# Eight copies of the M and decay rows in DRAM for the gated first attention: who reads which copy

## The chip, the cores and the metric

One core of a Trainium2 chip runs the whole program. The metric is the device time of one execution in microseconds. Before the change it is 1867.33 us, the median of three runs (1865.33 to 1870.69).

## The reference

Two layers, each an attention block and a feed-forward block, are added to a residual x of 8 sequences, 512 tokens and 256 features. The change touches only the first attention block, an mLSTM over 4 heads of 64 features. Cut to what matters:

```python
ig = gate_in @ igate_kernel + igate_bias          # gate_in = [q, k, v], one value per head and token
fg = gate_in @ fgate_kernel + fgate_bias
cs = cumsum(log_sigmoid(fg))
log_D = causal(cs[i] - cs[j]) + ig[j]
D = exp(log_D - max_j(log_D))
C = (q @ k.T) / sqrt(64) * D
h = (C / (max(|sum_j C|, exp(-max_j log_D)) + 1e-6)) @ v
x = x + tanh(g_xattn[0]) * layernorm_per_head(h) * outnorm_scale
```

After it come a ternary feed-forward, a 16-head softmax attention and a mixture of eight experts, which the change leaves alone.

## The kernel before

The program is a row of blocks; at the end of each block all engines meet, and none starts the next before all have finished. Two blocks matter here.

**The gates block** (`_gates`, from line 678). The gate values of all heads and sequences lie in tiles of 128 partitions by 512 tokens: head h has its eight sequences on partitions 32h to 32h+7. VectorE makes a = ig - cs and its running maximum M (line 794), ScalarE makes the decay exp(M of the chunk's start - M) (line 767). SyncE then stores both to DRAM: four DMAs for M, one for each head (line 723), and four for the decay (line 726), each of eight partitions by 2 KB. The DRAM tensors are `M_rows` and `decay_rows`, each laid out as head, sequence, token (lines 302 and 303). SyncE's last act in the block is to wait until all eight stores have landed (line 727).

**The mLSTM block** (`mlstm_phase`, from line 349). The work is 16 units: unit n is sequence b = n // 2 and the pair of heads c = n % 2. A unit takes the pair's two rows of M, spread over all 128 partitions (`load_m`, line 352: 128 x 2 x 512 floats, 512 KB, a source with step 0 over the partitions), and the pair's two decay rows, one on partitions 0 to 63 and one on 64 to 127 (`load_f`, line 357: two DMAs of 128 KB). Buffers are double, by n % 2. Once for each sequence the rows of k are loaded as well (`load_kn`, line 306, 512 KB).

- SyncE's queue is written out by hand, lines 363 to 377: M of units 0 and 1, decay of units 0 and 1, then k rows of sequence 2; then for each n from 2 on: at even n a wait until k of two sequences before is used (`kw_done`, line 372) and its k rows; a wait until ScalarE has read the old M (`d_exp`, line 374) and M of unit n; a wait until the old decay is used (`st_done`, line 376) and the decay of unit n.
- GpSimd masks M above the diagonal (`mask`, line 452, the instruction of line 457), when M has landed. In the profile the M tile has the name `gate_raw_weights`, whose space it uses.
- ScalarE makes D from it (`decay`, line 477, eight instructions of line 484), copies the centred v (line 493), the output (`copy_o`, line 496) and the squares (line 508).
- VectorE runs, for each unit n (lines 607 to 623): `weigh(n)` (line 566, scores times D), `states(n+1)` (lines 552 and 554), `q_decayed(n+2)` (line 535, which waits for the decay rows of unit n+2), and then at even n `normalize` and `normalizer` of earlier sequences (lines 574 to 600), at odd n `variance` (lines 584 to 587) and `k_weighted` (line 543).
- TensorE runs scores, products with the state, new state, centred v and the product with v (lines 434 to 446).

Of the kernel before, what the change touches and what calls it, by code (L numbers as in the profile page):

```python
# [7 lines left out]
F32 = mybir.dt.float32  # L8
# [7 lines left out]
P = 128  # L16
B, S, D = 8, 512, 256
# [3 lines left out]
H0, HD = 4, 64  # L21
# [8 lines left out]
ROUND = 12582912.0  # L30
LOWEST = -3.0e38
HUGE = 1.0e30

class Steps:
# [250 lines left out]
HP = H0 // 2  # L286
# [3 lines left out]
def mlstm_phase(nc, k, d, bw, ctxT, gi):  # L290
# [3 lines left out]
    with ctx:  # L294
# [4 lines left out]
        centre = sb("centre", [P, P])  # L299
        kn = sb("k_rows", [P, 2, NT, D])  # L300
        vc = sb("v_centred_and_ones", [P, 2, NT, H0, VW])
        m_d = nc.dram_tensor("M_rows", (H0, B, S), F32, kind="Internal").ap()
        f_d = nc.dram_tensor("decay_rows", (H0, B, S), F32, kind="Internal").ap()
        kn_in = [sem("k_rows_in0"), sem("k_rows_in1")]

        def load_kn(sp, b):
            src = d["ctx"][S * b:S * (b + 1), :].rearrange("(j p) e -> p j e", p=P)
            sp.dma_start(kn[:, b % 2, :, :], src).then_inc(kn_in[b % 2], 16)
# [18 lines left out]
        mb = gi.space[:, 0, :].rearrange("p (u r s) -> p u r s", u=2, r=2)  # L327
        dt = gi.space[:, 1, :].rearrange("p (u r s) -> p u r s", u=2, r=2)
        fb = sb("decay", [P, 2, S])
# [12 lines left out]
        m_in, f_in = [sem("m_in0"), sem("m_in1")], [sem("f_in0"), sem("f_in1")]  # L342
# [6 lines left out]
        with nc.Block() as block:  # L349
            @block.sync  # L350
            def _(sp):
                def load_m(n):
                    b, c, u = n // HP, n % HP, n % 2
                    src = m_d[HP * c:HP * c + 2, b:b + 1, :].rearrange("r a s -> a r s").broadcast_to([P, 2, S])
                    sp.dma_start(mb[:, u, :, :], src).then_inc(m_in[u], 16)

                def load_f(n):
                    b, c, u = n // HP, n % HP, n % 2
                    for r in range(2):
                        sp.dma_start(fb[HD * r:HD * (r + 1), u, :],  # L360
                                     f_d[HP * c + r, b:b + 1, :].broadcast_to([HD, S])).then_inc(f_in[u], 16)

                for n in range(2):
                    load_m(n)
                for n in range(2):
                    load_f(n)
                sp.wait_ge(kw_done, 1)
                load_kn(sp, 2)
                for n in range(2, NU):
                    b = n // HP + 2  # L370
                    if n % HP == 0 and b < B:
                        sp.wait_ge(kw_done, b - 1)
                        load_kn(sp, b)
                    sp.wait_ge(d_exp, n - 1)
                    load_m(n)
                    sp.wait_ge(st_done, n - 1)
                    load_f(n)
# [71 lines left out]
            def _(pool):  # L449
                huge = pool.to_reg(HUGE)  # L450

# [226 lines left out]
def _gates(nc, k, d, ctx, acol, enm, wcol, m_d, f_d, scale_row, early_loads, constants, bw, ctxT, gi):  # L678

    def sb(name, shape, dt=F32):
        return ctx.enter_context(nc.sbuf_tensor(f"gate_{name}", shape, dt))

    def sem(name):
        return ctx.enter_context(nc.semaphore(f"gate_{name}"))
# [10 lines left out]
    a = sb("a", [P, S])  # L696
    m = sb("M", [P, S])
    r = sb("neg_max", [P, S])
    f = sb("decay", [P, S])
# [8 lines left out]
    gates_done, moved, spread, turned = sem("gates_done"), sem("moved"), sem("spread"), sem("turned")  # L708
    load_ternary, add_up, quantize = _ternary_weights(nc, k, d, ctx, bw, gi)
    with nc.Block() as block:  # L710
        @block.sync
        def _(sp):
            sp.dma_start(bias[:], d["gate_bias"]).then_inc(bias_in, 16)
            sp.dma_start(scale_in[:], d["outnorm_scale"].rearrange("(a n) -> a n", a=1).broadcast_to([P, D])).then_inc(scale_loaded, 16)
            load_ternary(sp)
            early_loads(sp)
            sp.wait_ge(v_step, 3)
            sp.wait_ge(blank, 2)
            for h in range(H0):
                sp.dma_start(lfi[32 * h:32 * h + B, :], lf[32 * h + B:32 * h + 2 * B, :]).then_inc(moved, 16)  # L720
            sp.wait_ge(v_step, 6)
            for h in range(H0):
                sp.dma_start(m_d[h], m[32 * h:32 * h + B, :]).then_inc(spread, 16)
            sp.wait_ge(a_step, 4)
            for h in range(H0):
                sp.dma_start(f_d[h], f[32 * h:32 * h + B, :]).then_inc(spread, 16)
            sp.wait_ge(spread, 32 * H0)

        @block.gpsimd
# [1839 lines left out]
def build(nc, d, phases="abcd"):  # L2569
    with ExitStack() as ctx:  # L2570
        k = Core(nc, ctx)
        load_phase(nc, k, d)
        with ExitStack() as bctx:
            bw = BitnetWeights(nc, bctx)
            with nc.sbuf_tensor("ctxT", [P, DC, B * S], F32) as ctxT, ExitStack() as gctx:

                gi = GateInputs(nc, gctx)

                def first_loads(sp):
                    gi.load_kernels(sp, d)  # L2580
                    for b in range(2, B):
                        load_x(sp, k, d, b)
                    sp.dma_start(ctxT[:], d["ctxT"].rearrange("(c p) n -> p c n", p=P)).then_inc(k.ctx_in, 16)
                    gi.load_weights(sp, d)

                if "a" in phases:
                    norm_phase(nc, k, "n0", loads=first_loads, products=gi.stream_products(k))
                    mlstm_phase(nc, k, d, bw, ctxT, gi)
            if "b" in phases:
                bitnet_phase(nc, k, d, bw)  # L2590
# [60 lines left out]
```

## Time and profile before

| what | value |
|---|---|
| median of three runs | 1867.33 us (1865.33 to 1870.69) |
| the profiled execution | 1868.19 us |
| its span, first to last instruction | 1866.5 us |
| mean granted TensorE clock | 0.935 |
| PE, DVE, ACT, POOL busy | 88%, 68%, 51%, 49% of the span |

The profile is of one execution. The span is the stretch from its first instruction to its last; 1.7 us of the execution lie outside it. PE is TensorE's matmuls, PEld its weight loads, DVE VectorE, ACT ScalarE, POOL GpSimd, SP SyncE; SPq is the DMA queue that SyncE issues to. The granted clock is a share of 2.4 GHz. "Idle before" is the time in which an engine stood just ahead of an instruction, and the arrow names what ended it. Under a DMA view, a share of the DMA engines is the mean over the core's sixteen, and packets of under 512 B are in this stretch the writes that tell a semaphore that a DMA engine has finished its part.

### The profile page before, as it was taken

What the parts mean: (1) busy time and instruction counts of PE and PEld (TensorE: products, weight loads), DVE (VectorE), ACT (ScalarE), POOL (GpSimd) and SP (SyncE); (2) the same over time, 40 slices, a digit from 0 to 9 for tenths busy, and PEclk for the clock granted to TensorE, in tenths of its full rate; (3) what the DMA queues carried; (4) which work ended last, traced back from release to release, by engine and by line L of the source; (5) the groups of instructions that cost most, each with busy time, mean ns of one, the idle gap of its engine ahead of it and who ended that gap; (6) DMA issues with size and microseconds to landing.
All of it is one profiled execution on the core that took longest, in us unless ns stands there. A gap on an engine that the chain in (4) does not pass through costs nothing. (4 is left out here: it accounts for less than half of the span.)

```text
span 1866.5 us, 33538 instructions
## 1 busy us (share of the span) xinstructions
PE 1644.2 (88%) x10234; PEld 1303.6 (70%) x10251; DVE 1268.9 (68%) x2848; ACT 945.9 (51%) x2069; POOL 907.7 (49%) x1044
## 2 busy tenths in 40 slices
PE   5576829999969999999999999999999939999990
PEld 3376827777747778777777777777777727888870
DVE  5556866666657787887878888887888763443435
ACT  2243436666646666666666666666666622222210
POOL 2022334444336665676775766767667551222220
PEclk9687669999989999999999999999999968999995
DMA  6365224444452222222331322313322052222218
GB/s 235 87 136 104 56 93 156 164 146 161 154 169 79 75 86 74 73 80 87 97 97 52 97 86 83 97 54 105 93 82 74 24 161 64 72 68 69 72 56 273
DMA packets 115904, 190.83 MB, mean 102 GB/s; under 512 B 13312, under 2 KB 57472, under 8 KB 113472
## 3 DMA queue, kind: packets, MB, share of 16 engines
q1 hardware_dynamic: 104496, 167.29, 29.4%
q0 software_dynamic: 6480, 17.74, 2.6%
q10 hardware_dynamic: 4800, 4.20, 0.7%
q8 instruction: 68, 1.11, 0.2%
q14 instruction: 60, 0.49, 0.1%
HBM read 130.22 MB, written 58.89 MB: 101 GB/s over the span
## 5 line engine op out<-in xcount | busy, mean ns | idle before, releaser
L1871 POOL TENSOR_SCALAR xnT<-xnT,at_inverse_sums 128x512 f32<-128x512 f32 x512 | 346.8, 691 | 297.2 <-DVE at_inverse_sums L1738 296.3
L1522 PE MATMUL at_turned<-ident,xnT 128*128 128x128 f32 x2048 | 272.8, 274 | 2.5 <-POOL xnT L1871 1.9
L1522 PEld LDWEIGHTS at_turned<-ident,xnT 128*128 128x128 f32 x2048 | 236.3, 140 | 51.2 <-POOL xnT L1871 18.5
L1669 ACT ACTIVATE xnT<-at_scores_b,at_neg_max 128x512 f32<-128x512 f32 x256 | 176.6, 690 | 184.2 <-DVE at_neg_max L1744 182.5
L1744 DVE TENSOR_REDUCE at_neg_max<-at_scores_b 128x1 f32<-128x512 f32 x256 | 175.1, 684 | 20.7 <-PE at_scores_b L1514 18.8
L1669 ACT ACTIVATE xnT<-at_scores_a,at_neg_max 128x512 f32<-128x512 f32 x256 | 175.4, 685 | 0.1
L1744 DVE TENSOR_REDUCE at_neg_max<-at_scores_a 128x1 f32<-128x512 f32 x256 | 174.4, 681 | 0.2 <-PE at_scores_a L1514 0.2
L2387 POOL DMA_INDIRECT expert_result<-ex_y,ex_result_numbers x71 | 67.8, 955 | 216.5 <-DVE ex_result_numbers L2493 163.5
L1885 POOL TENSOR_TENSOR at_k_lo_twice<-at_k_raw,at_k_hi_twice 128x512 fp32r<-128x512 f32 x128 | 161.0, 1280 | 3.0 <-POOL rt_rows L2110 2.3
L2468 ACT ACTIVATE ex_hidden<-ex_h_psum 128x512 f32<-128x512 f32 x71 | 42.4, 597 | 206.1 <-PE ex_h_psum L2418 206.1
L1545 PE MATMUL at_out<-at_w,at_o_T 128*128 128x256 f32 x512 | 134.5, 385 | 8.3 <-DVE x_res L1759 7.6
L2434 PE MATMUL ex_y_psum<-route_w,ex_hidden_T 128*128 x568 | 134.4, 379 | 0.9 <-DVE ex_hidden_T L2483 0.9
L1751 DVE COPY xnT<-at_turned 128x512 f32<-128x512 f32 x128 | 86.6, 676 | 65.3 <-PE at_turned L1522 65.3
L1513 PE MATMUL at_scores_b<-at_k_hi_twice,at_q_stack 128*128 128x512 f32 x256 | 124.9, 488 | 2.7 <-DVE at_q_stack L1731 2.7
L1535 PE MATMUL at_out<-at_probs_T,at_v 128*64 128x256 f32 x1024 | 117.6, 382 | 1.7 <-DVE x_res L1759 1.7
L1535 PE MATMUL at_out<-xnT,at_v 128*64 128x256 f32 x1024 | 117.6, 382 | 0.0
L1751 DVE COPY at_probs_T<-at_turned 128x512 f32<-128x512 f32 x128 | 86.5, 676 | 45.4 <-PE at_turned L1522 45.4
L1677 ACT ACTIVATE xnT<-at_turned 128x512 f32<-128x512 f32 x128 | 76.4, 597 | 70.2 <-PE at_turned L1522 70.1
L2434 PEld LDWEIGHTS ex_y_psum<-route_w,ex_hidden_T 128*128 128x128 f32 x568 | 102.4, 190 | 12.2 <-issue 1.1
L2478 DVE TENSOR_TENSOR ex_rows_T_lo<-ex_rows_turned,ex_rows_T_hi 128x256 fp32r<-128x256 f32 x71 | 30.1, 425 | 112.9 <-ACT ex_rows_T_hi L2461 112.9
L1759 DVE SCALAR_TENSOR_TENSOR x_res<-at_out,tanh_gates,x_res 128x512 f32<-128x512 f32 x128 | 95.3, 745 | 15.8 <-PE at_out L1545 14.2
L1677 ACT ACTIVATE at_probs_T<-at_turned 128x512 f32<-128x512 f32 x128 | 76.4, 597 | 51.5 <-PE at_turned L1522 51.5
(305 smaller groups left out, 3820.4 us busy)
## 6 DMA issues: line engine op xcount, KB each, us to landing
at_k_raw<-k_rows SPq DMA_DIRECT2D x256, 128.0 KB
v_rows<-bn_v_out SPq DMA_DIRECT2D x32, 512.0 KB, 2.8
k_rows<-bn_k_out SPq DMA_DIRECT2D x32, 512.0 KB, 2.9
at_w_q<-wq_halves SPq DMA_DIRECT2D x64, 256.0 KB, 2.9
at_v<-v_rows SPq DMA_DIRECT2D x16, 1024.0 KB, 5.0
ex_rows<-expert_in SPq DMA_DIRECT2D x72, 128.5 KB, 2.1
gate_raw_weights<-M_rows SPq DMA_DIRECT2D x16, 512.0 KB, 6.4
x_res<-in_x SPq DMA_DIRECT2D x8, 512.0 KB, 5.1
```

The source lines that it names most:

```text
L1513: pe.matmul(bank[:], qs[:, u, hd, q], kh[:, u, hd, :], start=True, stop=False)
L1522: last = pe.transpose(tp[hd][:, j, :], pr[:, m, hd, j * P:(j + 1) * P], k.ident[:])
L1535: last = pe.matmul(op[HALVES[hd], g * 2 * P:(g + 1) * 2 * P], v[:, p // GP_, j, at:at + HD], pT[p % 2][:, g, hd, j, :], start=(j == 0), st ...
L1545: last = pe.matmul(op[:, t * D:(t + 1) * D], oT[:, (2 * g + t) * P:(2 * g + t + 1) * P], w0[:, p, :], start=True, stop=True)
L1669: act.activation(pr[:, m, hd, :], bank[:], ACT.Exp, bias=nmax[:, m, hd:hd + 1], accum_out=sums[:, m, hd:hd + 1]).then_inc(exped, 1)
L1677: act.activation(pT[u][:, m // 2, 0, :, at], tp[0][:], ACT.Copy).then_inc(a_copied, 1)
L1744: dve.tensor_reduce(nmax[:, m, hd:hd + 1], bank[:], AX.X, ALU.max, negate=True).then_inc(maxed, 1)
L1751: dve.tensor_copy(pT[u][:, m // 2, 1, :, at], tp[1][:]).then_inc(b_copied, 1)
L1759: dve.scalar_tensor_tensor(out=xs, in0=op[:].rearrange("p (t e) -> p t e", t=2), scalar=k.tg[:, 2:3], in1=xs, op0=ALU.mult, op1=ALU.add).t ...
L1871: pool.tensor_scalar(pr[:, m, hd, :], pr[:, m, hd, :], rinv[:, m, hd:hd + 1], 1.0, ALU.mult, ALU.mult).then_inc(normed, 1)
L1885: last = pool.tensor_tensor(kl[:, u, hd, :], kr[:, u, hd, :], kh[:, u, hd, :].bitcast(F32), ALU.subtract)
L2434: last = pe.matmul(yp[u][:], hT[:, u, f, :], ro.w2[:, bass.ds(e, 1), f, :], start=(f == 0), stop=(f == FC - 1))
```

## The change

The two DRAM tensors get a leading dimension of eight copies, and their rows are laid out so that the two rows of one unit lie side by side. The stores write each row eight times from the same partition. A unit's M load reads copy i for partitions 16i to 16i+15, with both rows as one run of 4 KB. Each of the two decay loads reads copy i for eight partitions. The first loads are issued in the order M 0, decay 0, M 1, decay 1.

```diff
+COPIES = 8
...
-        m_d = nc.dram_tensor("M_rows", (H0, B, S), F32, kind="Internal").ap()
-        f_d = nc.dram_tensor("decay_rows", (H0, B, S), F32, kind="Internal").ap()
+        m_d = nc.dram_tensor("M_rows", (COPIES, H0 // HP, B, HP, S), F32, kind="Internal").ap()
+        f_d = nc.dram_tensor("decay_rows", (COPIES, H0 // HP, B, HP, S), F32, kind="Internal").ap()
...
-                    src = m_d[HP * c:HP * c + 2, b:b + 1, :].rearrange("r a s -> a r s").broadcast_to([P, 2, S])
-                    sp.dma_start(mb[:, u, :, :], src).then_inc(m_in[u], 16)
+                    src = m_d[:, c, b, :, :].rearrange("i r s -> i (r s)").unsqueeze(1).broadcast_to([COPIES, P // COPIES, 2 * S])
+                    sp.dma_start(mb[:, u, :, :].rearrange("p r s -> p (r s)"), src).then_inc(m_in[u], 16)
...
-                        sp.dma_start(fb[HD * r:HD * (r + 1), u, :],
-                                     f_d[HP * c + r, b:b + 1, :].broadcast_to([HD, S])).then_inc(f_in[u], 16)
+                        src = f_d[:, c, b, r, :].unsqueeze(1).broadcast_to([COPIES, HD // COPIES, S])
+                        sp.dma_start(fb[HD * r:HD * (r + 1), u, :], src).then_inc(f_in[u], 16)
 
                 for n in range(2):
                     load_m(n)
-                for n in range(2):
                     load_f(n)
...
-                sp.dma_start(m_d[h], m[32 * h:32 * h + B, :]).then_inc(spread, 16)
+                sp.dma_start(m_d[:, h // HP, :, h % HP, :].rearrange("i b s -> b i s"),
+                             m[32 * h:32 * h + B, :].unsqueeze(1).broadcast_to([B, COPIES, S])).then_inc(spread, 16)
             sp.wait_ge(a_step, 4)
             for h in range(H0):
-                sp.dma_start(f_d[h], f[32 * h:32 * h + B, :]).then_inc(spread, 16)
+                sp.dma_start(f_d[:, h // HP, :, h % HP, :].rearrange("i b s -> b i s"),
+                             f[32 * h:32 * h + B, :].unsqueeze(1).broadcast_to([B, COPIES, S])).then_inc(spread, 16)
```

## Rows read from the trace of the kernel before

**Rows 1.** Waits between 65 and 225 us: us in total, times, longest.
```profile
POOL gate_raw_weights L457 <- DMA gate_raw_weights<-M_rows: 103.4, 14, 39.1
DVE ml_q_decayed L535 <- DMA ml_decay<-decay_rows: 43.5, 9, 10.1
```

**Rows 2.** Stretches: length, busy us (instructions) by engine, TensorE's clock, DMA share, GB/s.
```profile
20.00:40.00 20.00, 18.19 (x72) 10.20 (x71) 16.87 (x68) 6.51 (x12) 5.77 (x5) 1.00 0.95 367
...
80.00:85.00 5.00, 4.08 (x24) 3.60 (x24) 1.11 (x2) 0.00 (x0) 0.00 (x0) 0.50 0.68 119
...
150.00:155.00 5.00, 1.27 (x18) 1.01 (x17) 0.00 (x0) 0.00 (x0) 1.09 (x1) 0.91 1.01 127
...
185.00:190.00 5.00, 5.00 (x59) 4.86 (x58) 4.86 (x10) 3.56 (x10) 2.90 (x1) 1.00 0.27 71
```

**Rows 3.** Timeline of VectorE, start and length in us.
```profile
91.50 0.56 DVE L535 SCALAR_TENSOR_TENSOR ml_q_decayed<-xnT,ml_decay 128x384 f32<-128x384 f32 x1 [10.08 <-DMA ml_decay<-decay_rows]
92.45 0.56 DVE L535 SCALAR_TENSOR_TENSOR ml_q_decayed<-xnT,ml_decay 128x384 f32<-128x384 f32 x1 [0.40 <-DMA ml_decay<-decay_rows]
...
101.99 0.56 DVE L535 SCALAR_TENSOR_TENSOR ml_q_decayed<-xnT,ml_decay 128x384 f32<-128x384 f32 x1 [3.60 <-DMA ml_decay<-decay_rows]
...
107.26 0.56 DVE L535 SCALAR_TENSOR_TENSOR ml_q_decayed<-xnT,ml_decay 128x384 f32<-128x384 f32 x1 [2.60 <-DMA ml_decay<-decay_rows]
...
117.17 0.56 DVE L535 SCALAR_TENSOR_TENSOR ml_q_decayed<-xnT,ml_decay 128x384 f32<-128x384 f32 x1 [6.38 <-DMA ml_decay<-decay_rows]
...
134.58 0.56 DVE L535 SCALAR_TENSOR_TENSOR ml_q_decayed<-xnT,ml_decay 128x384 f32<-128x384 f32 x1 [5.19 <-DMA ml_decay<-decay_rows]
...
145.07 0.95 DVE L543 TENSOR_TENSOR ml_k_weighted<-ml_k_rows,ml_state_weight_cols 128x768 f32<-128x768 f32 x1
...
156.01 0.56 DVE L535 SCALAR_TENSOR_TENSOR ml_q_decayed<-xnT,ml_decay 128x384 f32<-128x384 f32 x1 [7.36 <-DMA ml_decay<-decay_rows]
...
166.54 0.96 DVE L543 TENSOR_TENSOR ml_k_weighted<-ml_k_rows,ml_state_weight_cols 128x768 f32<-128x768 f32 x1
...
176.27 0.56 DVE L535 SCALAR_TENSOR_TENSOR ml_q_decayed<-xnT,ml_decay 128x384 f32<-128x384 f32 x1 [6.61 <-DMA ml_decay<-decay_rows]
```

**Rows 4.** Timeline of SyncE's DMA issues, start and length in us.
```profile
75.63 1.33 SPq L723 DMA_DIRECT2D M_rows<-gate_M  x4
77.01 1.31 SPq L726 DMA_DIRECT2D decay_rows<-gate_decay  x4
80.42 0.90 SPq L355 DMA_DIRECT2D gate_raw_weights<-M_rows  x2
...
146.05 0.38 SPq L308 DMA_DIRECT2D ml_k_rows<-in_ctx  x1
146.48 0.50 SPq L355 DMA_DIRECT2D gate_raw_weights<-M_rows  x1
147.03 1.11 SPq L360 DMA_DIRECT2D ml_decay<-decay_rows  x2
148.18 0.59 SPq L355 DMA_DIRECT2D gate_raw_weights<-M_rows  x1
```

**Rows 5.** SyncE's own waits, 60 to 215 us.
```profile
SPq L308 <- DVE ml_k_weighted L543: 57.7, 5, 16.2
...
SPq L710 <- DMA decay_rows<-gate_decay: 1.2, 1, 1.2
```

**Rows 6.** DMA view, 75 to 80.4 us: GB/s in 40 slices of 0.135 us, packets, share.
```profile
GB/s 0 0 0 0 0 0 0 0 0 0 76 30 15 91 30 61 46 15 91 30 46 61 15 91 30 61 46 15 91 30 0 0 0 0 0 0 0 0 0 0
DMA packets 128, 0.13 MB, mean 24 GB/s; under 512 B 64, under 2 KB 64, under 8 KB 128
...
q1 hardware_dynamic: 128, 0.13, 13.8%
```

**Rows 7.** DMA view, 181.4 to 187 us, one M load, then decay loads: slices of 0.14 us.
```profile
DMA  0000000245445554547565557469003100226456
GB/s 0 0 0 0 0 0 0 102 161 205 176 176 176 190 190 132 161 176 205 161 190 176 161 132 190 132 205 132 0 15 132 73 0 0 73 102 219 132 205 146
```

**Rows 8.** DMA issues of the whole span: count, KB each, median us to landing.
```profile
gate_raw_weights<-M_rows SPq DMA_DIRECT2D x16, 512.0 KB, 6.4
...
ml_k_rows<-in_ctx SPq DMA_DIRECT2D x8, 512.0 KB, 3.8
ml_decay<-decay_rows SPq DMA_DIRECT2D x32, 128.0 KB, 7.3
```

**Rows 9.** Timeline of GpSimd, the masks of 85.98 and 153.22 us.
```profile
85.98 1.10 POOL L457 TENSOR_SCALAR_AFFINE_SELECT gate_raw_weights<-gate_raw_weights 128x1024 f32<-128x1024 f32 x1 [39.08 <-DMA gate_raw_weights<-M_rows]
...
153.22 1.09 POOL L457 TENSOR_SCALAR_AFFINE_SELECT gate_raw_weights<-gate_raw_weights 128x1024 f32<-128x1024 f32 x1 [4.43 <-DMA gate_raw_weights<-M_rows]
```

## The prediction

> **What bounds the kernel now.** I read the waits first, since the change is one of transfers. Between 65 and 225 us two engines wait for the rows that it touches: GpSimd for M, 103.4 us in 14 times, and VectorE for the decay rows, 43.5 us in 9 times [rows 1]. The longest of GpSimd's, 39.1 us, is only the time since its last work two blocks earlier. Which wait costs anything, the stretches and the timeline of VectorE tell. From 185 to 190 us VectorE is busy 4.86 us of 5 [rows 2] and no longer waits for rows: the last of the nine waits is at 176 us [rows 3]. So in the last third of the block the loads are free, and only the first two thirds, 80 to 176 us, can gain.
>
> There a cycle runs through the loads. SyncE sits at the k rows until VectorE has used up an older set (57.7 us, 5 times) [rows 5]. At 146.02 us that use ends (145.07 + 0.95), and within 2.1 us SyncE issues k rows, M and decay of one unit, from 146.05 [rows 3, 4]. VectorE takes up the decay rows at 156.01 us after 7.36 us idle, works on, and ends the next use at 167.50 [rows 3]. The round is 21.5 us: 10.0 for transfers and 11.5 of VectorE's work. Waits of this kind, 5.2 to 7.4 us, come four times (117, 135, 156 and 176 us); the smaller ones are 3.6, 2.6 and 1.3 us, and the first units wait 10.1 and 0.4 [rows 3]. Nothing else ends so late in these rounds: the mask is done 154.3, before the decay rows land [rows 9].
>
> How fast do the rows come? In a full load stretch the sixteen DMA engines move 367 GB/s at a busy share of 0.95, so one engine moves 24.1 GB/s, and 2 KB cost it 85 ns [rows 2]. A single M load in the quiet part runs for some twenty slices of 0.14 us at about 176 GB/s with the engines only half busy, and from 150 to 155 us, where M and decay loads overlap, all engines are busy at 127 GB/s [rows 2, 7]. That every partition reads the same row is visibly slower than an ordinary load; this is what eight copies would relieve.
>
> **The change, part by part.**
>
> *The stores.* Their number stays at eight, but each grows from 16 KB to 128 KB, eight times the same 2 KB from each of eight partitions. They are on the path whole: SyncE waits for all of them before the block ends, it does so already now (1.2 us) [rows 5], and no other engine has work. Today 64 packets of 2 KB and 64 semaphore writes go out, eight of each for a store: a store from eight partitions uses eight DMA engines, not sixteen [rows 6]. The traffic fills 20 slices, 2.7 us, at 131 KB / 2.7 = 48 GB/s; the engines' time is 0.138 x 16 x 5.4 = 11.9 us, thus 186 ns for a packet that costs 85 in a large load [rows 2, 6]. So they hinder each other while on average only 4.4 of eight are active (11.9 / 2.7).
> - Lower end: no hindrance, 8 x 24.1 = 193 GB/s, 1049 KB in 5.4 us, 2.7 more than now.
> - Middle: each packet stays at 186 ns, 64 of them on each engine, 11.9 us, 9.2 more.
> - Upper end: today's 48 GB/s is all that eight partitions give, 21.6 us, 18.9 more.
>
> A burst of one store shows 76 to 91 GB/s in one slice and little in the next two, so 16.4 KB take about 0.3 us and 55 GB/s is a fair reading; 1049 / 55 = 19.1 us, 16.4 more. With all eight engines always active the hindrance should not fall, so I take the upper part, **+17 us**. The block would end near 97 us instead of 80.4 [rows 4]. TensorE's clock costs nothing on top: after the stores it already stands at 0.50, 1.2 GHz [rows 2].
>
> The Trainium skill (SBUF — State Buffer, "Door 1: The DMA port swizzle") says that four neighbouring partitions share one DMA port of about 27 GB/s, whatever the number of engines. Eight partitions would then give 54 GB/s, by which the eight stores take an estimated 19.3 us, 16.6 more. The trace's 48 to 55 GB/s [rows 6] agrees.
>
> *The loads.* Number and bytes stay; M's packets become 4 KB. SyncE's issue times are short (0.5 to 1.1 us for one unit's) [rows 4] and hide behind landings. From the issue of the k rows to the decay's landing today: 3.8 us for the k rows [rows 8], of which 524 KB / 367 = 1.4 are data and 2.4 latency; M lands at 153.2 [rows 9], the decay near 156.0. No row shows a load whose source has eight rows and whose destination has 128 partitions, so its rate is bounded:
> - Best: sixteen engines at 367 GB/s. M and decay are 786 KB, 2.1 us; the stretch is 2.4 + 1.4 + 2.1 = 5.9 us instead of 10.0, 4.1 less, four times: 16.4. The three smaller waits go (7.5). The first two units' rows land after 2.4 + 4.3 = 6.7 us instead of 12.0 (92.45 - 80.42), 5.3 less. Together -29.
> - Middle: eight engines at 193 GB/s: 786 KB take 4.1 us, the stretch 7.9, 2.1 less four times; about 3 of the smaller waits; the start 2.4 + 8.1 = 10.5, 1.5 less. Together -13.
> - Worst: half of that, 97 GB/s, if the eight engines hinder each other in pairs as the stores do: 8.1 us, the stretch 11.9, 1.9 more four times; the start 18.6, 6.6 more; the units between, some 3. Together +17.
>
> The nearest row is today's own load into the same tile, 127 to 176 GB/s [rows 2, 7], and that is between middle and worst; at 130 to 150 GB/s a unit's rows take 5.2 to 6.0 us, the stretch 9.0 to 9.8, and the start is 0.5 to 2.5 later. I take **0** for the loads. The order M, decay, M, decay brings the first unit's decay rows forward, but VectorE needs both units' ahead of its first state (its queue runs on both), so that is 0 too.
>
> The Trainium skill (DMA: Bandwidth & Descriptors, "Why a DMA increments its semaphore by 16 and not by 1") states that the engines used are the largest number up to 16 that divides the outermost count of both sides. The new source's outermost count is 8, so the loads would run on eight engines where today's, outermost 128, run on sixteen. By it the -29 is out of reach. Eight semaphore writes for each store of eight partitions agree [rows 6]; of a load no row shows it yet.
>
> **Sum.** Against the profiled execution: 1868.2 + 17 + 0 = 1885.2 us. The median of the runs is 0.9 lower, so 1884.3, said as 1884. A change within 0.3%, 5.6 us, can't be told from none.
>
> **Rivals.**
> 1. *Faster: the loads are freed on all sixteen engines.* The place is VectorE's decay waits, the price -29, and it decides when it exceeds the stores' +17 (it needs a load rate above about 220 GB/s). For it speaks 367 against 127 to 176 GB/s [rows 2, 7]; against it the outermost count of 8. 1867.3 + 17 - 29 = 1855 us; with cheap stores still less. Chance 0.13.
> 2. *The stores cost, the loads gain on eight engines.* 1867.3 + 17 - 13 = 1871 us. For it: each engine has a copy of its own, so nothing is shared in DRAM. Chance 0.20.
> 3. *The stores are nearly hidden* by packets that overlap better when sent in a row, +3 to +9, and the loads give 0 to -13: 1858 to 1876 us, mostly near 1867. For it: today's stores are issued 0.33 us apart [rows 4], so 48 GB/s may be the issue's pace. Chance 0.12.
> 4. *Both sides hinder.* +17 and +17: 1901 us. By the skill's port rule above, engines that write partitions 16 apart by 16 in step meet in pairs on a port. Chance 0.15.
>
> The forecast has 0.40. The range 1861 to 1901 leaves out the faster part of 1 and 3 and the tail above 4. Faster by over 0.3% (below 1861.7): all of 1, a little of 3: 0.15. Within 0.3%: the rest of 3 and part of 2: 0.16. Slower: 0.69.
>
> **What would show it.** Right: 512 packets of 2 KB in the stores at about 55 GB/s, the first load of M issued near 97 us, SyncE's wait for the stores grown to some 17 us; M and decay loads with eight semaphore writes for each; the waits for decay rows in sum near 43 us. Wrong: stores done by 90 us or earlier; M landing in 3 us or less at a rate over 200 GB/s; VectorE's waits at 117 to 176 us gone; or a time under 1862 us.

## The result and the profile after

| | before | changed |
|---|---|---|
| median, four runs each | 1868.8 us (1865.3 to 1870.7) | 1888.3 us (1886.5 to 1891.2) |
| ratio | | 1.0104, 95% interval 1.0082 to 1.0125 |
| the profiled execution / its span | 1868.19 / 1866.5 us | 1891.15 / 1889.2 us |

The change costs 19.5 us. The forecast was 1884, slower, with a range of 1861 to 1901. It had started from the median of three runs before, 1867.3; the fourth run lifts that to 1868.8.

The profile after has two places that answer to the forecast. First SyncE's DMA issues, start and length in us (answering to [rows 4]):

```profile
75.38 5.32 SPq L725 DMA_DIRECT2D M_rows<-gate_M  x4
80.75 8.73 SPq L729 DMA_DIRECT2D decay_rows<-gate_decay  x4
94.39 0.66 SPq L358 DMA_DIRECT2D gate_raw_weights<-M_rows  x1
...
144.53 0.37 SPq L311 DMA_DIRECT2D ml_k_rows<-in_ctx  x1
144.94 0.58 SPq L358 DMA_DIRECT2D gate_raw_weights<-M_rows  x1
145.56 1.18 SPq L364 DMA_DIRECT2D ml_decay<-decay_rows  x2
```

The mLSTM block begins at 94.39 us instead of 80.42 [rows 4], 14.0 us later. Issuing the eight stores now takes 14 us too (5.32 + 8.73): the four decay stores take 1.7 to 2.5 us each to issue, near the 2.7 us in which 131 KB drain at 49 GB/s, so SyncE hands them out about as fast as they drain. What is left for its wait at the end of the block is 4.5 us, where it was 1.2 [rows 5]. The DMA view of 75 to 94.4 us, in 40 slices of 0.485 us, shows the drain (answering to [rows 6]):

```profile
GB/s 0 0 46 55 38 59 42 55 42 51 51 51 46 110 63 38 59 38 59 42 63 72 114 89 51 55 51 59 89 110 72 84 76 46 51 51 38 38 8 0
DMA packets 576, 1.05 MB, mean 54 GB/s; under 512 B 64, under 2 KB 64, under 8 KB 576
```

It holds 512 packets of data and 64 semaphore writes, eight for each of the eight stores. For long stretches the rate is about 49 GB/s, the rate of before, although eight engines now have work all the time. So the 48 GB/s of [rows 6] was not the pace of the issues. Three times the rate doubles. By the bytes moved up to there, 262 KB at the first, these are the places where the engines pass from heads 0 and 1 (partitions 0 to 39) to heads 2 and 3 (64 to 103) or back.

Second, the loads. Waits between 65 and 250 us, and VectorE's long round with its start at the k rows (answering to [rows 1, 3]):

```profile
POOL gate_raw_weights L459 <- DMA gate_raw_weights<-M_rows: 125.1, 14, 54.9
DVE ml_q_decayed L537 <- DMA ml_decay<-decay_rows: 51.7, 9, 9.4
```

```profile
143.54 0.95 DVE L545 TENSOR_TENSOR ml_k_weighted<-ml_k_rows,ml_state_weight_cols 128x768 f32<-128x768 f32 x1
...
155.97 0.56 DVE L537 SCALAR_TENSOR_TENSOR ml_q_decayed<-xnT,ml_decay 128x384 f32<-128x384 f32 x1 [9.37 <-DMA ml_decay<-decay_rows]
...
166.45 0.95 DVE L545 TENSOR_TENSOR ml_k_weighted<-ml_k_rows,ml_state_weight_cols 128x768 f32<-128x768 f32 x1
```

From the end of one use of k rows (144.49) to the decay rows are 11.5 us, where they were 10.0. A lone M load with its two decay loads, 204.3 to 212.1 us in slices of 0.195 us (answering to [rows 7]):

```profile
DMA  0000003624455564545671454554536453200000
GB/s 0 0 0 0 0 0 21 147 105 189 189 147 168 168 168 105 126 126 168 168 168 42 126 189 105 147 116 116 189 126 189 158 179 126 95 11 0 0 0 0
DMA packets 281, 0.79 MB, mean 102 GB/s; under 512 B 24, under 2 KB 24, under 8 KB 280
```

Three loads, 24 semaphore writes: each runs on eight engines. The same three loads before had 48:

```profile
DMA packets 433, 0.79 MB, mean 101 GB/s; under 512 B 48, under 2 KB 48, under 8 KB 432
```

M's 524 KB take about 3.6 us, 145 GB/s, where 21 slices of [rows 7] make 2.9 us, 178 GB/s. The next block shows what all of it adds up to; its first ScalarE instructions, the kernel before and the changed one (first and last start in us):

```profile
L1245 ACT ACTIVATE bn_xn<-x_res,bn_token_cols x32: 583/593/599, 251.9 to 468.8; 128x256 f32 x24, 128x256 f32<-128x256 f32 x8
```

```profile
L1249 ACT ACTIVATE bn_xn<-x_res,bn_token_cols x32: 583/592/599, 274.5 to 491.6; 128x256 f32 x24, 128x256 f32<-128x256 f32 x8
```

They start 22.6 us later: 14.0 from the stores and 8.6 from the loads, in this pair of executions. The medians differ by 19.5, and the profiled execution of the changed kernel is the slowest of its four. The 8.6 is the upper end of what the loads cost, as the experiments show.

### The profile page after: what moved, and what is told of

The parts are those of the page before. It is cut to its first block and busy times, and to the rows that moved or that the text cites. A ratio compares the mean times of both kernels' runs of the same rounds, so it can differ in the third digit from the quotient of the medians.

```text
span 1889.2 us, 33538 instructions
## 1 busy us (share of the span) xinstructions
PE 1638.6 (87%) x10234; PEld 1299.5 (69%) x10251; DVE 1267.8 (67%) x2848; ACT 946.1 (50%) x2069; POOL 910.3 (48%) x1044
## 5 line engine op out<-in xcount | busy, mean ns | idle before, releaser
L1748 DVE TENSOR_REDUCE at_neg_max<-at_scores_b 128x1 f32<-128x512 f32 x256 | 174.8, 683 | 20.9 <-PE at_scores_b L1518 18.9
L1748 DVE TENSOR_REDUCE at_neg_max<-at_scores_a 128x1 f32<-128x512 f32 x256 | 173.9, 679 | 0.2 <-PE at_scores_a L1518 0.2
L1681 ACT ACTIVATE at_probs_T<-at_turned 128x512 f32<-128x512 f32 x128 | 76.4, 597 | 51.7 <-PE at_turned L1526 51.7
```

Of the source, the lines that this page charges most:

```text
L1681: act.activation(pT[u][:, m // 2, 0, :, at], tp[0][:], ACT.Copy).then_inc(a_copied, 1)
L1748: dve.tensor_reduce(nmax[:, m, hd:hd + 1], bank[:], AX.X, ALU.max, negate=True).then_inc(maxed, 1)
```

## The experiments

Each time is compared with runs of the kernel before on the same chip.

### The stores alone, and the loads alone

The first kernel takes the eight-fold stores and keeps the old loads, each reading copy 0. The edit is cut to the store of M; the decay's is alike, and both tensors get a leading dimension of eight:

```diff
-m_d[h], m[32 * h:32 * h + B, :]
+m_d[:, h, :, :].rearrange("i b s -> b i s"), m[32 * h:32 * h + B, :].unsqueeze(1).broadcast_to([B, 8, S])
```

> Eight-fold stores as in the changed kernel, loads exactly as before (every partition reads copy 0, old layout, old order). Theory (the stores cost 14 us, all on the path, and the loads the rest): the M and decay stores take some 17 to 18 us at 49 GB/s, the first M load is issued near 94.4 us, the waits for decay rows stay at 43 to 44 us in sum, and the time is 13 to 15 us above the kernel before. Rival (the slow first part of the mLSTM block comes from DRAM still busy with copies): the waits for decay rows grow here too, to 50 us or more, and the time is 20 us above.

Measured: 1883.6 against 1866.6 us, ratio 1.0084 (1.0067 to 1.0101), which is 15.7 us (17.0 by the medians). The first M load is issued at 94.34 us and the decay waits are 42.5 us in sum: as the theory has it. The time is 1 to 2 us above the 13 to 15 expected, which lies inside the interval (12.5 to 18.9 us).

The second keeps the changed loads and writes the same amount of DRAM bytes from all 128 partitions. M comes from a constant tile and the decay from all rows of its tile, so the kernel leaves out the right values (edit cut to the store of M):

```diff
-for h in range(H0):
-    sp.dma_start(m_d[...], m[32 * h:32 * h + B, :].unsqueeze(1).broadcast_to([B, COPIES, S]))
+for n in range(2):        # big: a tile filled with 1000.0
+    sp.dma_start(m_rows[P * n:P * (n + 1), :], big[:])
```

> The loads as in the changed kernel, from eight copies; the stores write the same DRAM bytes in four DMAs of 128 partitions each (M from a constant tile, decay from all rows of its tile), so the values are not the reference's. Theory: four stores of 256 KB from all partitions take 3 to 7 us in all, so the first M load goes out at 81 to 84 us; the loads keep their 140 to 180 GB/s and the waits for decay rows stay near 52 us; time 6 to 12 us above the kernel before. Rival (eight copies relieve the shared row and only the stores cost): waits for decay rows under 35 us and a time below the kernel before.

Measured: 1873.9 against 1866.6 us, ratio 1.0037 (1.0027 to 1.0047), 6.9 us; first M load at 80.95 us, decay waits 45.7 us. Stores of the same 1 MB from 128 partitions drain in under 3 us at 350 to 420 GB/s and leave the first M load only 0.5 us later than the old small ones, so what remains is the loads: they lose some 6 us and gain nothing. The two parts, 0.84% and 0.37%, make up the whole change (1.04%) within the intervals. One point missed: the decay waits were expected near 52 us and are 45.7. The profiled execution is the fastest of the nine, 1870.8 us.

How much one execution varies shows in the length of the mLSTM block, from the issue of the first M load to the first instruction of the next block. With the old loads it is 171.5 us before, 173.6 with the stores alone and 172.5 in the kernel with only the order changed (below). With the eight-engine loads it is 180.1 in the changed kernel, 172.9 here, and 173.9 and 176.5 in the two kernels of the next section. So the loads cost some 3 us between these averages, 2.5 to 3.7 as the rest of the whole change (by the medians and by the ratios), and some 6 in the kernel that has them alone. The sign is clear in that kernel; the size is known no better than 3 to 9 us.

### Why the stores are slow

Two kernels keep everything of the change and give half of the stores to ScalarE's DMA queue. They differ only in which heads each queue has:

```diff
# apart
-for h in range(H0):       # SyncE
+for h in (0, 1):          # SyncE;  ScalarE: (2, 3)
# together
+for h in (0, 2):          # SyncE;  ScalarE: (1, 3)
```

> The changed kernel, with the stores of heads 0 and 1 (partitions 0 to 39) issued by SyncE and those of heads 2 and 3 (partitions 64 to 103) by ScalarE's DMA queue, between and behind its activations. Theory (eight neighbouring partitions give out some 49 GB/s, whatever the number of engines or the DRAM side does): the two streams read from different groups of partitions and the traffic of the overlap runs at 90 to 100 GB/s; the first M load goes out at 86 to 90 us instead of 94.4. Rival (eight DMA engines, or DRAM writes of copies, are the limit): 49 GB/s stays and the first M load goes out at 94 us or later.

> As the other kernel with two queues, but SyncE issues heads 0 and 2, ScalarE heads 1 and 3, so that the two streams read mostly from partitions 32 apart (0 to 7 beside 32 to 39, then 64 to 71 beside 96 to 103). Theory with the port rule (partitions 32 apart share a port): little is won while the two streams are in step, 50 to 65 GB/s, first M load at 91 to 95 us. Rival (any second queue helps): the same gain as in the other kernel.

One run each: 1882.2 and 1888.0 us, the kernel before 1868.2. The first M load goes out at 90.44 and at 93.63 us. The DMA views, 76 to 90.4 us in slices of 0.36 us for the first and 75.5 to 93.6 us in slices of 0.45 us for the second:

```profile
GB/s 0 0 51 46 57 51 46 51 51 108 80 74 63 63 68 114 154 85 68 108 108 120 91 74 74 68 125 97 114 85 131 120 108 91 51 51 46 23 0 0
```

```profile
GB/s 0 27 45 54 54 41 50 54 41 59 45 50 50 104 63 54 41 50 59 36 54 77 77 131 113 72 63 72 104 100 68 95 81 91 50 36 27 23 5 0
```

Both have eight semaphore writes for each store, the same two queues and the same DRAM rows, and in both the engines' share stays within 0.5 of sixteen, as eight engines would have it. With heads 0 and 1 against 2 and 3 the rate is mostly 70 to 130 GB/s after the first 2.5 us. So neither eight engines nor the DRAM rows hold it at 49.

The other kernel tests less than it was built for. Taken by queue in steps of half a microsecond, its packets come from one queue at a time until 81.5 us, apart from a short overlap at 78.5, though ScalarE issued its first store at 75.75 us, 0.2 us after SyncE. Its first 5 us near 50 GB/s are therefore those of single stores. Both queues have packets for neighbours 32 apart mainly from 82 to 84 us, and there the sum is 41 to 57 GB/s. In the first kernel, too, ScalarE's queue moves nothing before 79 us, when SyncE's first store has gone out; hence its first 2.5 us at 49 GB/s, and a start at 90.4 us instead of 86 to 90. Why the second queue waits for that is open.

The firmer evidence is the single queue. In the kernel with the stores alone the DRAM rows lie in another order, each head in a block of its own. Its view of 75 to 94.4 us in slices of 0.485 us has the rises at the same places as the changed kernel:

```profile
GB/s 0 0 51 51 51 51 46 55 38 55 46 55 46 110 55 46 55 38 59 42 68 68 127 80 55 55 55 59 89 114 72 84 63 42 59 42 42 34 4 0
```

From head 0 to head 1 (partitions 0 to 7, then 32 to 39; 131 KB, near the eighth slice) nothing rises; from head 1 to head 2 (64 to 71) the rate doubles, and so it does between the stores of M and of the decay, and again in the decay. So the limit is on the side of the partitions read. Partitions 32 apart share it, and partitions 64 apart do not, as the Trainium skill's page SBUF — State Buffer ("Door 1: The DMA port swizzle") has it.

### Whether the shared row was slow

The changed loads can't profit from copies if sharing a row costs nothing. One kernel keeps the new layout and order, but a single copy, and so loads on sixteen engines (edit cut to the load of M):

```diff
-COPIES = 8
+COPIES = 1
...
-src = m_d[:, c, b, :, :].rearrange("i r s -> i (r s)").unsqueeze(1).broadcast_to([COPIES, P // COPIES, 2 * S])
+src = m_d[:, c, b, :, :].rearrange("i r s -> i (r s)").broadcast_to([P, 2 * S])
```

> One copy, but the new layout (a unit's two rows side by side, one packet of 4 KB for M) and the new issue order; loads with step 0 over all partitions, so on sixteen DMA engines. Theory (neither packet size nor order matters, the shared row or the engines do): within 3 us of the kernel before, waits for decay rows 38 to 48 us. Rival (4 KB packets are themselves slower, or the order M, decay, M, decay costs the first units): 3 us or more above before.

Measured: 1853.5 against 1866.6 us, ratio 0.9919 (0.9900 to 0.9938). The theory fell: all partitions still share one row, and the kernel is 13 us faster than before by the medians, 15 by the ratio. Its lone M load, 168.9 to 174 us in slices of 0.13 us, moves at 320 to 480 GB/s for about 1 us where the old one had 176 throughout [rows 7]. It trails off at the end, so the whole load takes some 2.1 us against 2.9:

```profile
DMA  0000000000589979977654311000000538547675
GB/s 0 0 0 0 0 0 0 0 0 0 225 353 386 386 321 418 482 321 289 257 225 161 129 64 64 32 0 0 0 0 0 96 112 225 145 145 257 241 273 193
```

A kernel in which no two partitions share a row gives the bound of what copies could reach. It has the stores of the loads-only kernel and, like that one, leaves out the right values (edit cut to the load of M):

```diff
+src = m_d.rearrange("i c b r s -> (i c b) (r s)")
```

> Every partition reads a row of its own (128 different rows for M, 64 for each decay load), sixteen engines, stores as in the loads-only kernel; the values are not the reference's. This is the best case that copies could reach. Theory (the shared row holds the old loads at about 176 GB/s, and eight engines that meet on ports hold the new ones): M and decay land at over 300 GB/s, the waits for decay rows fall to 10 to 20 us in sum, and the time is 15 to 30 us below the kernel before, less the 1 to 4 us of the larger stores. Rival (latency and SyncE's order, not the rate, make the waits): waits stay above 35 us and the time within 5 us of before.

Measured: 1853.2 against 1866.6 us, ratio 0.9923 (0.9904 to 0.9942), decay waits 28.6 us. Neither the time nor the waits are better than with the single shared copy (1853.5 and 23.2 us). So with sixteen engines and a unit's rows side by side, sharing costs nothing that these runs show. This kernel also has the stores of the loads-only kernel, and differs from it in the loads alone: 1853.2 us against 1873.9. Sixteen engines instead of eight are one part of that, since an engine moves at most 24.1 GB/s in the fullest stretch [rows 2], which makes 193 for eight. They don't explain why the eight reach only 145. The copies also lie 64 KB apart in DRAM, where the rows here lie 4 KB apart. No run tells the two apart. The waits did not fall to 10 to 20 us, and the gain is 13 to 14 us, not the 15 to 30 that I expected: in this kernel, from the end of one use of k rows to the take-up of the decay rows it is still 7.9 us (135.52 to 143.39 us) instead of 10.0, where I had reckoned with 5.9.

What then was wrong with the old load? Its layout and its order are two suspects. The order alone:

```diff
 for n in range(2):
     load_m(n)
-for n in range(2):
     load_f(n)
```

> The kernel before with only the first four issues in the order M 0, decay 0, M 1, decay 1. The one-copy kernel came out 13 us below before against my expectation; this tells the order from the layout. Theory (the run of 4 KB instead of two of 2 KB makes the difference): within 2 us of before, waits for decay rows 40 to 45 us, M loads still at 176 GB/s. Rival (the order brings the first units forward and the later rounds with them): 4 us or more below before.

Measured: 1869.3 against 1869.9 us, ratio 0.9995 (0.9986 to 1.0005), decay waits 47.8 us. The order is worth nothing. Then the load's form, two runs of 2 KB, with rows of its own for each partition, the runs 4 KB apart. M comes from a constant tile, so this kernel leaves out the right values too:

```diff
-src = m_d[HP * c:HP * c + 2, b:b + 1, :].rearrange("r a s -> a r s").broadcast_to([P, 2, S])
+src = m_d[:, :, 0, :]                      # M_rows is (P, 2, 2, S)
```

> The kernel before, but M loads read two separate runs of 2 KB for each partition from rows of its own (nothing shared); decay loads as before; the M values are not the reference's. Theory A (sixteen engines on the same 2 KB row at a time are what held the old M load at 176 GB/s; a row of 4 KB gives twice that): a lone M load in the last third goes over 300 GB/s. Theory B (a load with two runs for each partition is issued slower, shared or not): it stays near 176 GB/s.

One run: 1854.5 against 1869.9 us, decay waits 16.5 us, the lone M load at 200 to 395 GB/s in its main part (some 2.6 us in all). Theory B fell: the form is not slow. Theory A had put the blame on the sharing of a 2 KB row. The kernel that decides keeps the sharing and the two runs, and only moves them from 16 KB apart to 4 KB:

```diff
-m_d = nc.dram_tensor("M_rows", (H0, B, S), ...)
+m_d = nc.dram_tensor("M_rows", (H0 // HP, B, HP, 2, S), ...)
...
+src = m_d[c, b:b + 1, :, 0, :].broadcast_to([P, 2, S])
```

> The kernel before, every partition still reading the same two runs of 2 KB, but these 4 KB apart in DRAM instead of 16 KB. Theory A (a shared run of 2 KB is what is slow; only longer runs help): a lone M load stays near 176 GB/s and the time near before. Theory B (the distance of the two shared runs matters): the rate goes to 250 GB/s or more and the time 8 us or more below before.

One run: 1855.6 against 1868.2 us, decay waits 23.8 us. Its lone M load, 167.6 to 173 us in slices of 0.135 us:

```profile
DMA  0000000000067999999954320000033545345552
GB/s 0 0 0 0 0 0 0 0 0 0 15 273 288 379 379 379 410 379 379 364 182 167 137 91 30 30 0 0 0 121 137 197 152 197 137 167 212 182 182 106
```

379 GB/s with packets of 2 KB, all from two shared rows. Theory A fell too. The other three lone M loads of this kernel peak at 389 to 399 GB/s as well, while nine lone loads in the four kernels with the old distance (before, stores only, order only, k rows later) never pass 225, in slices of 0.2 us. What held the old load at 176 GB/s was that the sixteen engines read two shared rows 16 KB apart; by what mechanism, no run shows. Whether 16 KB apart is also slow when each partition has rows of its own was not tried, nor other distances, so how distance and sharing work together stays open.

### Whether the eight engines meet in pairs

The changed loads in pieces of 32 partitions (edit cut to M; the decay's loads are cut up alike):

```diff
-src = m_d[:, c, b, :, :].rearrange("i r s -> i (r s)").unsqueeze(1).broadcast_to([COPIES, P // COPIES, 2 * S])
...
+row = m_d[:, c, b, :, :].rearrange("i r s -> i (r s)").unsqueeze(1).broadcast_to([COPIES, 4, 2 * S])
+for q in range(4):
+    sp.dma_start(mb[32 * q:32 * (q + 1), u, :, :].rearrange("p r s -> p (r s)"), row)
```

 Theory (the eight engines meet in pairs when each writes 16 partitions): a lone M load in the last third moves at 180 to 195 GB/s instead of 140 to 150, and the decay waits fall below the changed kernel's 52 us, to 40 to 47. Rival (eight engines give 140 to 150 GB/s whatever they write, or DRAM holds them): the rate does not change.

One run: 1885.7 against 1869.9 us, decay waits 39.1 us. The waits are 12.6 us below those of the changed kernel, a little more than expected, and 7 to 11 below the 45.7 to 49.6 of the other kernels with its loads; but the lone M load did not get faster. It runs at 110 to 200 GB/s (195.5 to 203 us, slices of 0.19 us):

```profile
DMA  0000000561436524375333344233335313433342
GB/s 22 11 0 0 0 0 0 109 109 66 153 131 197 153 109 197 153 131 131 131 131 131 131 175 175 109 87 131 131 87 87 120 66 87 109 131 142 109 142 87
```

In this form SyncE needs 0.67 us for each issue (four in 2.67 us), 131 KB / 0.67 = 196 GB/s at best, and each piece has its own tail. So this is inconclusive: what the pairs cost is argued, not shown. What keeps eight engines at 145 GB/s and not at 193 stays open, the pairs as well as the distance of the copies, which is a rival since the distance of 16 KB mattered above. That the load of the changed kernel runs on eight engines is shown by its semaphore writes.

### Where the gain was all along

The waits for decay rows stand behind SyncE's wait for the k rows' buffer (57.7 us, [rows 5]). The kernel before, with the k rows put behind the unit's own rows:

```diff
-if n % HP == 0 and b < B:
-    sp.wait_ge(kw_done, b - 1)
-    load_kn(sp, b)
 sp.wait_ge(d_exp, n - 1)
 load_m(n)
 sp.wait_ge(st_done, n - 1)
 load_f(n)
+if n % HP == 0 and b < B:
+    sp.wait_ge(kw_done, b - 1)
+    load_kn(sp, b)
```

> The kernel before with only the load of k rows put behind the unit's M and decay loads. Theory (the cycle goes through SyncE's wait for the k rows' buffer): the four long waits for decay rows go although the M loads keep 176 GB/s; the sum falls under 25 us and the time is 10 to 20 us below before. Rival (the rate is what counts): within 5 us of before.

Measured: 1845.2 against 1868.2 us, ratio 0.9887 (0.9864 to 0.9909), although M still comes at the old rate (two lone loads, at most 225 GB/s). The gain is 21 us by the ratio, a little over the 10 to 20 expected. The decay waits are 17.3 us, 10.1 of them the first, and SyncE's wait for the k rows' buffer falls from 57.7 to 11.1 us. Both edits together, one copy side by side and the k rows later:

> The one-copy kernel, with the load of k rows put behind the unit's M and decay loads in SyncE's queue. Theory (the remaining decay waits, 23 us in sum in the one-copy kernel, stand behind SyncE's wait for the k rows' buffer, not behind a rate): the waits fall under 10 us and the time is 8 to 15 us below the one-copy kernel, 1839 to 1846 us. Rival (GpSimd's and ScalarE's part of the rounds takes over): waits fall, the time stays within 5 us of 1853.5.

Measured: 1842.3 against 1869.9 us, ratio 0.9849 (0.9830 to 0.9868); it is faster than either alone, by less than their sum. The decay waits are 8.4 us. In two stretches in the middle of the block VectorE is now busy nearly throughout (length, then busy us of PE, PEld, DVE, ACT, POOL, clock, DMA share, GB/s):

```profile
120.00:125.00 5.00, 2.71 (x28) 2.41 (x26) 4.76 (x9) 3.53 (x10) 1.11 (x1) 1.00 0.40 136
...
150.00:155.00 5.00, 3.97 (x47) 3.67 (x46) 4.90 (x8) 2.53 (x8) 1.25 (x1) 1.00 0.20 76
```

Before, the second of these stretches had 0.00 us of VectorE's work [rows 2] and the first 3.58. The kernel runs ahead of the old one, so the same stretch holds other units, and not all are as full: 160 to 165 us has 2.72. The sum of the waits is the safer measure.

## The prediction, point by point

- **The round through the loads bounds the first two thirds of the block.** Right. It is what the k-rows kernel takes away, for 21 us (1.13%).
- **The stores, +17 us.** The mechanism was right: all of it on the path, eight engines, the partitions' side as the limit at 49 GB/s. The size was 1 to 3 us too large: the mLSTM block starts 14.0 us later, and the kernel with the stores alone costs 15.7 us (12.5 to 18.9). Missed was that neighbouring stores of different halves overlap: three times the rate doubles for a while. Missed too was where SyncE spends the time: I expected its wait for the stores to grow to some 17 us, but it grew to 4.5, as issuing the stores already took 14.
- **The loads, 0.** A term that was too small: 8.6 us in the profiled pair, 6.9 in the kernel with the loads alone, 3.7 as what the stores leave of the whole by the ratios and 2.5 by the medians. The measured cost lies within the bounds, -29 to +17. The rate that I went by, 130 to 150 GB/s, came true, but the stretch of the round did not become 9.0 to 9.8 us; it is 11.5. The sum let 786 KB follow the k rows. In the trace the next unit's M is already on its way, and what differs is how much is left behind the fast start. Before, k rows and M moved at 340 to 430 GB/s together, and 0.8 MB was left from the end of that burst to the decay rows; on eight engines the burst is shorter, and 1.1 MB is left at the same low rate. The DMA views from the end of the burst to the decay rows, before (150.2 to 156 us) and changed (147.9 to 156 us):

```profile
DMA packets 422, 0.78 MB, mean 135 GB/s; under 512 B 48, under 2 KB 48, under 8 KB 421
```

```profile
DMA packets 369, 1.14 MB, mean 141 GB/s; under 512 B 27, under 2 KB 29, under 8 KB 368
```

  The sum for the start has a slip as well: at 150 GB/s the two units' rows land 0.9 us later, not 0.5. That the loads would run on eight engines was right. The Trainium skill's rule (DMA: Bandwidth & Descriptors, "Why a DMA increments its semaphore by 16 and not by 1") was what told eight engines from sixteen ahead of any row, and the 24 semaphore writes agree with it.
- **"That every partition reads the same row is visibly slower than an ordinary load."** Wrong. The row showed 176 GB/s, and I put the cause where the change put it. Shared rows are read at 379 GB/s; what the row showed was the distance of 16 KB between the two. The rival built on it priced the freed loads at -29; with no sharing and sixteen engines they give -13 to -14.
- **The order, 0.** Right, 0.9995 (0.9986 to 1.0005).
- **The waits for decay rows near 43 us.** They rose to 51.7, and are 45.7 to 49.6 in the other three profiles with these loads.

The stores were 1 to 3 us too dear and the loads 3 to 9 too cheap. The two errors partly cancel, so that the sum, 1884, is only 4 us below the measured 1888.3 owes something to luck; 1.5 of the 4 are the base, 1867.3 instead of 1868.8.

## What to carry to other kernels

Before data are copied to relieve a shared read, find out whether sharing is what is slow: one kernel with a single copy in another layout needed no larger stores and gained 13 to 15 us here. A leading dimension of eight in a DMA's access pattern put the whole transfer on eight engines here, which then moved M at 145 GB/s, and stores from eight neighbouring partitions drained at 48 to 49 GB/s whether each row was written once or eight times. And where a queue written out by hand waits for one buffer ahead of unrelated loads, try moving that wait behind them before making the loads faster: 21 us here, against 13 to 15 from the rate, and both together 28 (1.51%).

## What the runs showed of the hardware that I had not expected

- Sixteen DMA engines that all read the same two runs of 2 KB moved 176 GB/s with the runs 16 KB apart in DRAM and 379 GB/s with them 4 KB apart. A shared run of 4 KB moved at 320 to 480 GB/s. These are the rates of the middle of a load; with its tail a whole load took some 2.1 us instead of 2.9.
- Stores queued in a row from partitions 0 to 39 and then 64 to 103 overlap at the seam, in both kernels with eight-fold stores: 110 to 127 GB/s for a slice or two instead of 49.
- Two stores of eight partitions issued by SyncE and ScalarE within 0.2 us of each other did not run side by side at first: ScalarE's queue moved its first packets about 3 us later, when SyncE's store was through.
